# Two-block attention visits, four score banks and a three-bank product ring in a fused LayerNorm, attention and expert-FFN kernel

**Profiler page.** How to read it: one execution, slowest core, us unless ns; L and a number is a source line. 1 busy time by engine, 2 the same in 40 slices (tenths; PEclk the granted TensorE clock), 3 DMA queues, 4 the chain that set the end, 5 groups by cost and what they waited for, 6 DMA issues and landing times.

```text
span 4562.6 us, 64204 instructions; the slowest of 8 cores (4535.5 to 4562.6 us)
## 1 busy us (share of the span) xinstructions
PE 4192.8 (92%) x19730; PEld 1757.6 (39%) x19730; DVE 2138.7 (47%) x3388; ACT 1592.5 (35%) x2001; POOL 1432.2 (31%) x1395
## 2 busy tenths in 40 slices
PE   6899889999978999999977998899999899999998
PEld 3343333443423444444433433334434344444443
DVE  5654444555544444445554533334454444444445
ACT  2213444333333333333322134343333333333332
POOL 1213443333033333333201134433330433333330
PEclk9999999999989999999988999999999999999999
DMA  7875355666735455555656653445456445555443
GB/s 147 156 121 115 69 89 92 118 111 107 156 82 108 86 96 109 106 103 99 122 138 123 119 104 65 98 74 109 100 114 139 84 93 109 109 102 102 92 101 106
DMA packets 207186, 487.22 MB, mean 107 GB/s; under 512 B 39176, under 2 KB 43400, under 8 KB 205328
## 3 DMA queue, kind: packets, MB, share of 16 engines
q0 software_dynamic: 114944, 272.75, 40.1%
q1 hardware_dynamic: 91920, 210.38, 14.5%
HBM read 697.01 MB, written 58.72 MB: 166 GB/s over the span
## 4 chain that ended last, share of the span: by engine, by line
PE 79%; DMA 8%; ACT 4%; issue 3%; DVE 3%; POOL 2%; SPq 1%; DVEq 0%; ACTq 0%; POOLq 0%
PE pF L620 34%; PE pF L730 31%; DMA out<-xt 4%; PE pV L694 4%; PE pS L679 4%; DMA xt<-x 3%; ACT X L842 2%; PE pF L653 2%; ACT L818 1%; POOL acc L450 1%; PE pS L705 1%; PE pS L564 1%; ACT hl L818 1%; PE pS L570 1%; PE pV L570 1%
## 5 line engine op out<-in xcount | busy, mean ns | idle before, releaser
L620 PE MATMUL pF<-xn,W 128*128 128x512 bf16 x8192 | 1813.5, 381 | 9.9 <-ACT h L796 9.9
L1084 DVE TENSOR_TENSOR y<-pF,y 128x512 f32<-128x512 f32 x1728 | 1182.5, 690 | 934.7 <-PE pF L730 820.2
L796 ACT ACTIVATE h<-pF,b1s 128x512 bf16<-128x512 f32 x1024 | 697.1, 687 | 1318.0 <-PE pF L620 1315.8
L620 PEld LDWEIGHTS pF<-xn,W 128*128 128x128 bf16 x8192 | 785.6, 98 | 953.5 <-issue 34.7
L730 PE MATMUL pF<-W,h 128*128 128x512 bf16 x4096 | 1000.8, 381 | 4.1 <-DVE y L1084 3.7
L454 POOL TENSOR_TENSOR acc<-acc,X 128x1024 f32<-128x1024 f32 x384 | 816.9, 2127 | 337.1 <-ACT X L842 326.9
L842 ACT ACTIVATE X<-pS 128x1024 bf16<-128x1024 f32 x512 | 524.3, 1024 | 956.3 <-PE pS L681 408.9
L730 PE MATMUL pF<-W,hs 128*128 128x512 bf16 x3072 | 771.8, 388 | 18.1 <-DVE y L1084 18.1
L409 POOL DMA_DIRECT2D W<-w x512 | 276.3, 540 | 1511.2 <-PE pF L620 1468.1
L1008 DVE TENSOR_TENSOR hs<-h 128x512 bf16<-128x512 bf16 (+1 forms) x192 | 98.6, 514 | 1023.5 <-ACT h L796 1023.5
L730 PEld LDWEIGHTS pF<-W,h 128*128 128x128 bf16 x4096 | 370.8, 98 | 504.3 <-issue 112.7
(11 more groups left out here) (123 smaller groups left out, 2103.1 us busy)
## 6 DMA issues: line engine op xcount, KB each, us to landing
W<-w POOLq DMA_DIRECT2D x512, 256.0 KB, 4.4
W<-w POOLq DMA_DIRECT2D x208, 512.0 KB, 6.9
W<-w2s SPq DMA_DIRECT2D x192, 512.0 KB, 6.3
w2s<-W SPq DMA_DIRECT2D x64, 512.0 KB, 7.8
xt<-x SPq DMA_DIRECT2D x64, 256.0 KB, 4.0
out<-xt SPq DMA_DIRECT2D x64, 256.0 KB, 3.9
xt<-x SPq DMA_DIRECT2D x24, 512.0 KB, 10.2
qws<-qw POOLq DMA_DIRECT2D x32, 256.0 KB, 4.4
```

What stands on the lines that cost most here:

```text
L620: mm = e.matmul(F[r % 4], W1[:, u, cc, :], xn[half][:, cc, ts * 512:(ts + 1) * 512], start=(cc == 0), stop=(cc == 7))
L796: e.activation(out=h[:, u, ts * 512:(ts + 1) * 512], in_=F[RG[gc, i] % 4], func=AF.Gelu, bias=b1[:, uh * 8 + u, e_i:e_i + 1]).then_inc(s_h, 1)
L1084: e.tensor_tensor(out=yt, in0=F[RP[gc, s] % 4], in1=b2bc[:, dh, :] if c == 0 and prod in FIRST else yt, op=ALU.add).then_inc(s_y, 1)
```

**Timings so far.**

| | before |
|---|---|
| median of three runs | 4554.77 us |
| the profiled execution's own time | 4564.18 us |
| its span, slowest core (of 4535.5 to 4562.6 us) | 4562.6 us |
| TensorE busy | 4192.8 us (92%) |
| VectorE busy | 2138.7 us (47%) |
| ScalarE busy | 1592.5 us (35%) |
| GpSimd busy | 1432.2 us (31%) |
| granted TensorE clock, mean, core 1 | 0.974 |

**Reference program.**

```python
xn = layernorm(x)                                   # x: 16 x 2048 x 1024
q = xn @ q_w.T + q_b
xd = depthwise_conv3_stride2(xn) + conv_b           # 1024 keys for 2048 queries
k, v = xd @ k_w.T + k_b, xd @ v_w.T + v_b           # 16 heads of 64
s = softmax(q k.T / 8) v @ out_w.T + out_b
logits = xn @ gate_w.T + gate_b                     # 8 experts, top 1
norm_g = g / (g + 1e-6)                             # g: the top gate
h = gelu(xn @ w1[e] + b1[e])                        # all 8 experts, hidden 2048
y = sum_e (h @ w2[e] + b2[e]) * norm_g
out = x + s * silu(y)
```

**Patch.** A visit now takes two key blocks: four score banks (2048 columns of `pS`) are filled, exponentiated by one ScalarE instruction, and consumed by two value pairs at the next visit. Values have one bank, `pV`, which ScalarE copies to `Vs` when a job ends. The product ring has three banks in place of four, and the order of products is changed to fit. The denominators move from the product phase to the gate phase of the next chunk (after its groups 3 and 7), and their inverse becomes a VectorE `reciprocal`. GpSimd still adds all exponents, for each job into its own half of `acc`. In odd passes the two-job chunk is chunk 8, not chunk 0. Layer norm is spread over more chunks (`LN1` in the gate phase, `LN2` in the product phase), convolution and output groups have new places, and loads of `x` and of keys are issued earlier. The core of the diff:

```diff
-SLOT1 = [1, 4, 7, 10, 13, 16, 19, 22]
-SLOT2 = [1, 2, 4, 5, 7, 8, 10, 11, 13, 14, 16, 17, 20, 22, 23, 25]
-LAST = {1: 25, 2: 27}
-DEN0 = 19
-VISIT = {0: {}, 1: {s: k for k, s in enumerate(SLOT1)}, 2: {s: k for k, s in enumerate(SLOT2)}}
+VISIT = {0: {}, 1: {1: 0, 7: 1, 13: 2, 19: 3},
+         2: {1: 0, 4: 1, 7: 2, 10: 3, 13: 4, 16: 5, 19: 6, 22: 7}}
+LAST = 25
+DENI = [3, 7]
...
-ORDER = [(P1, 0), (P1, 1), (P2, 0), (P2, 1), (P6, 0), (P6, 1), (P7, 0), (P7, 1),
-         (P5, 0), (P5, 1), (P4, 0), (P4, 1), (P3, 0), (P3, 1)]
+BANKS = [[(P2, 0), (P1, 0), (P6, 0), (P5, 0), (P3, 0), (P1, 3), (P6, 3), (P5, 3), (P3, 3), (P2, 3)],
+         [(P2, 1), (P1, 1), (P6, 1), (P5, 1), (P3, 1), (P7, 0), (P4, 0), (P7, 1), (P4, 1)],
+         [(P2, 2), (P1, 2), (P6, 2), (P5, 2), (P3, 2), (P7, 2), (P4, 2), (P7, 3), (P4, 3)]]
+ORDER = [BANKS[s % 3][s // 3] for s in range(28)]
 OPENS = (P1, P2, P7)
 WSLOT = {P1: 0, P2: 1, P3: 2, P5: 3, P6: 4, P7: 5, P4: 6}
 DEST = {P1: (0, 0), P2: (0, 0), P6: (1, 0), P7: (1, 1), P5: (1, 1), P4: (1, 0), P3: (0, 1)}
-FIRST = (P1, P6, P7, P3)
...
-LNB = {1: 8, 2: 12, 17: 16, 18: 20, 33: 24, 34: 28}
+LN1 = {1: {0: 10}, 2: {0: 14}, 17: {0: 16}, 18: {0: 18}, 19: {0: 20}, 20: {0: 22},
+       33: {0: 24, 1: 26}, 34: {0: 30}}
+LN2 = {0: 8, 1: 12, 33: 28}
+LNI = [7, 13]
+XLOAD = {(0, "top"): 8, (0, 12): 10, (1, "top"): 12, (1, 12): 14, (16, 4): 16, (17, 1): 18,
+         (18, 1): 20, (19, 1): 22, (32, 4): 24, (33, "top"): 26, (33, 1): 28, (33, 12): 30}
 XT_NEED = [8, 16, 24, 32]
-CONV0 = {0: (0, 3), 1: (3, 6)}
+XN_DONE = [8 + 2 * sum(1 for g in LN1 for i in LN1[g] if g <= gc)
+           + 2 * sum(1 for g in LN2 if g < gc) for gc in range(NGC)]
+CONV1 = {0: (0, 3), 1: (3, 6), 2: (6, 8), 33: (1, 3), 34: (4, 8)}
+CONV2 = {32: {12: (0, 0)}, 33: {20: (0, 3)}}
+for g_ in (2, 34):
+    CONV2[g_] = {s_: (1, n_) for n_, s_ in enumerate((2, 6, 10, 14, 18))}
 
...
-        pS = ps("pS", [128, 1024], F32)
-        pV0 = ps("pV0", [128, 512], F32)
-        pV1 = ps("pV1", [128, 512], F32)
-        pF = [ps(f"pF{i}", [128, 512], F32) for i in range(4)]
+        pS = ps("pS", [128, 2048], F32)
+        pV = ps("pV", [128, 512], F32)
+        pF = [ps(f"pF{i}", [128, 512], F32) for i in range(3)]
         F = [t[:, :] for t in pF]
-        M = [pS[:, 0:512], pS[:, 512:1024], pV0[:, :], pV1[:, :]]
...
-            def sums(n, kc):
-                e.wait_ge(s_ex, 8 * n + kc + 1)
-                if kc == 1:
+            def sums(n, v, j):
+                m = 4 * n + v
+                s = 2 * (m % 2)
+                e.wait_ge(s_ex, m + 1)
+                if v == 0:
                     if n > 0:
-                        e.wait_ge(s_sp, 2 * n)
-                    e.tensor_tensor(out=acc[:, :], in0=X[:, 0, :], in1=X[:, 1, :],
-                                    op=ALU.add).then_inc(s_sum, 1)
+                        e.wait_ge(s_sp, 2 * (n - j))
+                    if n % 16 < 12 and n > 0:
+                        for k in range(4):
+                            e.wait_ge(s_st[k], 16 * 4 * (n // 16))
+                    if n % 32 < 12:
+                        e.wait_ge(s_kv, 32 * (n // 32 + 1))
+                    e.tensor_tensor(out=acc[:, j, :], in0=X[:, s, :], in1=X[:, s + 1, :],
+                                    op=ALU.add).then_inc(s_sum[j], 1)
                 else:
-                    e.wait_ge(s_sum, 7 * n + kc - 1)
-                    e.tensor_tensor(out=acc[:, :], in0=acc[:, :], in1=X[:, kc % 2, :],
-                                    op=ALU.add).then_inc(s_sum, 1)
+                    for k in range(2):
+                        e.wait_ge(s_sum[j], SUMB[n] + 2 * v - 1 + k)
+                        e.tensor_tensor(out=acc[:, j, :], in0=acc[:, j, :], in1=X[:, s + k, :],
+                                        op=ALU.add).then_inc(s_sum[j], 1)
 
...
             def ring_free(r):
-                if r >= 4:
-                    kind, v = RUSER[r - 4]
+                if r >= 3:
+                    kind, v = RUSER[r - 3]
                     e.wait_ge({"h": s_h, "q": s_q, "y": s_y}[kind], v)
 
...
                 p, c = gc // NCHK, gc % NCHK
                 b, half = p // 2, p % 2
                 nj = NJOB[gc]
-                pend = gc > 0 and NJOB[gc - 1] > 0
+                pend = NJOB[gc - 1] if gc > 0 else 0
+
+                def denominators(n, j):
+                    e.wait_ge(s_sp, 2 * (n + 1))
+                    e.wait_ge(s_ex, 4 * JB[gc])
+                    for d in range(2):
+                        e.matmul(M[j][0:64, :], ones[:, 0:64], hl[j][:, d, 0:512],
+                                 start=(d == 0), stop=(d == 1))
+                        mm = e.matmul(M[j][64:128, :], ones[:, 0:64], hl[j][:, d, 512:1024],
+                                      start=(d == 0), stop=(d == 1))
+                    mm.then_inc(s_den, 1)
+
                 for i in range(16):
                     u, ts = group(gc, i)
...
+                    if gc in LN1 and i in (LNI[0], LNI[0] + 1) or \
+                            gc in LN1 and 1 in LN1[gc] and i in (LNI[1], LNI[1] + 1):
+                        second = i >= LNI[1]
+                        T = LN1[gc][int(second)] + i - LNI[int(second)]
+                        e.wait_ge(s_b2v, 2)
+                        e.wait_ge(s_ex, 4 * JB[gc])
+                        e.wait_ge(s_fa, 16 * p)
+                        transposes(T)
+                    for j in range(pend):
+                        if i == DENI[j]:
+                            denominators(JB[gc] - pend + j, j)
+                    if c == 0 and p > 0 and i < 10:
+                        o_group(p - 1, 6 + i)
                 for j in range(nj):
...
-                def scores(k):
-                    n, kc = JB[gc] + k // 8, k % 8
+                def scores(v):
+                    n = JB[gc] + v // 4
                     g = n // 2
-                    m = 8 * JB[gc] + k
-                    if k == 0:
+                    m = 4 * JB[gc] + v
+                    if v == 0:
                         e.wait_ge(s_k, 16 * (b + 1))
                         e.wait_ge(s_v, 16 * (b + 1))
-                        e.wait_ge(s_xe, [16, 24, 32, 32][p] if c > 2 else XT_NEED[p])
+                        e.wait_ge(s_xe, XN_DONE[gc])
                         e.wait_ge(s_fa, 16 * p)
                         if c == 13:
                             e.wait_ge(s_gv, 9 * p + 1)
                         if pend:
-                            e.wait_ge(s_rb, 2 * JB[gc] - 1)
-                    if nj == 2 and k == 12:
-                        e.wait_ge(s_rb, 2 * JB[gc] + 1)
-                    if kc == 0:
+                            e.wait_ge(s_rc, JB[gc])
+                    if v % 4 == 0:
                         e.wait_ge(s_q, n + 1)
                         e.wait_ge(s_kp[g % 2], 16 * (g // 2 + 1))
                     if m > 0:
                         e.wait_ge(s_ex, m)
-                    ks = slice(kc * 128, (kc + 1) * 128)
-                    e.matmul(pS[:, 0:512], kp[g % 2][0:64, ks],
-                             q[0:64, n % 2, :], start=True, stop=True)
-                    e.matmul(pS[:, 512:1024], kp[g % 2][64:128, ks],
-                             q[64:128, n % 2, :], start=True, stop=True).then_inc(s_sc, 1)
-
-                def values(k):
-                    n, kc = JB[gc] + k // 8, k % 8
+                    for k in range(2):
+                        kc = 2 * (v % 4) + k
+                        ks = slice(kc * 128, (kc + 1) * 128)
+                        e.matmul(M[2 * k], kp[g % 2][0:64, ks],
+                                 q[0:64, n % 2, :], start=True, stop=True)
+                        mm = e.matmul(M[2 * k + 1], kp[g % 2][64:128, ks],
+                                      q[64:128, n % 2, :], start=True, stop=True)
+                    mm.then_inc(s_sc, 1)
+
+                def values(v):
+                    n = JB[gc] + v // 4
                     g = n // 2
-                    pv = PV[n % 2]
-                    if kc == 0:
-                        if n >= 2:
-                            e.wait_ge(s_ao, n - 1)
+                    m = 4 * JB[gc] + v
+                    if v % 4 == 0:
+                        e.wait_ge(s_ve, n)
                         e.wait_ge(s_vp[g % 2], 16 * (g // 2 + 1))
-                    e.wait_ge(s_ex, 8 * n + kc + 1)
-                    st, sp_ = kc == 0, kc == 7
-                    e.matmul(pv[0:64, :], vpp[g % 2][:, kc, 0:64],
-                             X[:, kc % 2, 0:512], start=st, stop=sp_)
-                    e.matmul(pv[64:128, :], vpp[g % 2][:, kc, 64:128],
-                             X[:, kc % 2, 512:1024], start=st, stop=sp_).then_inc(s_av, 1)
-
-                def denominators(n, exps):
-                    e.wait_ge(s_sp, 2 * (n + 1))
-                    e.wait_ge(s_ex, exps)
-                    if c == 13:
-                        e.wait_ge(s_gv, 9 * p + 1)
-                    for d in range(2):
```

(188 more changed lines are left out.)

347 lines of the change are left out of this document (172 added, 175 removed).

**Forecast.** TensorE, busy 92% of the span, was taken to bound the kernel, short of waits and interrupting attention matmuls. 4555 - 250 - 20 - 70 + 45 = 4260, less about 20 for the tail: 4240 us, range 4175 to 4320.

**After the run.** Faster: a run takes 9.2% less time than it did.

The kernel after takes 4137.96 us against 4554.03 us for the kernel before on the same chip: a ratio of 0.9085 (95% interval 0.9069 to 0.91), 416 us less.

What follows compares the result with a forecast made beforehand.

Steps and rivals of the forecast that it cites:

- The visits: Attention visits between product groups: two blocks in one visit, 1.24 us replacing 1.52, 256 visits saving about 70 us.
- The four waits: TensorE's four waits holding most of its idle time: all move off the path, 250 of 305 us back.
- transposes on the layer norm: TensorE's transposes wait 105.2 us behind layer norm; spreading it over more chunks and transposing later moves this off the path.
- values on the exponents: Value matmuls wait 101.9 us for ScalarE's 1.02 us exponents, often covered by one product group; three groups will cover them.
- first scores on the inverse: A chunk's first scores wait 71.3 us behind the Ln/Exp inverse; a VectorE reciprocal in the gate phase removes this.
- one key load: TensorE waits 26.2 us on a key load; loading keys a chunk ahead moves it off the path.
- What gets tighter: New stalls in the product phase, from GpSimd's additions and the three-bank product ring, add 45 us to the time.
- the product ring of three banks: Product groups: VectorE delays over about 1.7 us reach TensorE, from layer norm, convolution and final sums; costs 20 to 30 us.
- late exponents and first denominators: Two-job chunks: GpSimd's fourteen additions, 30 us beside some 34 us of product phase, cost 15 to 20 us in twelve chunks.
- The clock: Product matmuls after long waits run slower, 2.77 us for eight instead of 1.89; about 20 us should return.
- The tail: Final tail of the kernel: most output groups now run inside the last chunk, about 20 us less.

**Why the prediction was wrong.**

The prediction was 4240 us (4175 to 4320); the kernel takes 4138, below the range. The direction and the largest term, the waits, were right. Two steps failed most: 45 us were added for stalls that the change was said to bring, and hardly any came on top of the waits already counted; and the half clock behind the waits was priced at 20 us, where 58 are measured. The visits were priced at 70 us and brought 90. With the 45 left out, and 58 and 90 us in place of 20 and 70, the same sum gives 4137 us.

**What brought the gain.** TensorE stopped waiting. Its idle time fell from 369.8 to 91.8 us, 278 of the 426.6 us between the two profiles, and with the waits went the half clock behind them, worth 58 us more. The remaining 91 us are fewer interruptions of the product groups by attention matmuls. Put into the kernel before with its one-block visits, a second buffer for GpSimd's running sum, denominators inverted later by VectorE, later transposes and results in buffers of their own brought it to 4371 us, 184 us less. The other 233 us are read from the traces, which are 241 us apart: from that kernel to the changed one, TensorE's idle time falls by 125 us (values on exponents 83 to 14, transposes on layer norm 87 to 33) and the loss to half clock by 25, and some 90 are the visits. The spread of the layer norm over more chunks was not tried alone; the six chunks that held it before take 480 us together with the four parts and 406 us in the changed kernel, while three chunks at the ends of passes, which took other work, grew by 16 (medians of the eight cores).

**The four waits (transposes on the layer norm, values on the exponents, first scores on the inverse, one key load): 250 of 305 us back.** Right: 304.6 became 47.1, 257 us. But for two of them the cause or the remedy named was not the one that counted, so the number is in part luck.

**Why the values waited.** The prediction said that one product group does not cover a 1.02 us exponent. That holds for 56 waits of 0.41 us, 23 of the 102 us. It was the wrong cause for the costly part. The twelve waits of 4.69 us, 56 of the 102, came from GpSimd's one buffer: the second job's sum could not begin until VectorE had split the first job's, and ScalarE and TensorE stood behind it. A second buffer alone took 70 us off (4489 us) and left 63 us of short waits. The profile named ScalarE, which had itself waited 5.75 us for GpSimd, which had waited 5.65 us for VectorE. The change gives each job its own half of the sum's buffer, and so removed this too, though the prediction gave it no price.

**The key load.** The prediction credited its going to keys loaded a chunk ahead. Storing results from buffers of their own, with the keys loaded as before, removed it entirely and took 45 us off: the load had stood behind stores in its queue. The change has both; the stores alone sufficed.

**What gets tighter: 45 us.** This term failed. The prediction added 20 to 30 us for the product ring of three banks in place of four and 15 to 20 for late exponents and first denominators. With three banks product groups waited 17.5 us for VectorE, with four 21.8: 14.7 of those had been one wait at a pass's last outputs, whose going outweighed the smaller ring. With four banks and results in buffers of their own the wait was 7.3 us, so the smaller ring, with the layer norm and convolution moved beside it, cost about 10 us. Late exponents and first denominators cost 14.2 and 0.8 us; the 14.2 are within the 47 us left above, so they were counted twice.

**The clock: 20 us.** Mis-sized, 58 us measured. The prediction took the half clock from one wait of 4.69 us and a few more like it; the mean clock of 0.974 over the whole span of 4562.6 us already said that some 240 us ran at half clock. Every wait of 4.6 us or more was followed by such a stretch: layer norm, ends of passes and two-job chunks alike.

**The visits: 70 us.** Mis-sized. Two blocks cost 1.19 us, not 1.24, in place of 1.52 for two single ones; cutting the visits of the changed kernel in two again cost 0.35 us a visit in chunks without waits, 90 us in all. An interruption costs about 0.33 us at both lengths. A pair of attention matmuls as wide as a product, at a product's pace, takes 0.216 us (four products in 0.864); 0.76 us for a one-block visit less two pairs, and 1.19 less four, come out alike. The Trainium skill, "TensorEngine Tiling (Array Packing)", section "Key Properties", says that changing the tiling mode drains TensorE. The trace agrees in where the surcharge sits: by the starting times of a one-block visit 0.10 us beyond the matmuls' pace pass at the change from products to values, 0.12 from values to scores and 0.10 from scores back to products. That it is a drain that takes this time, no run here shows.

**The tail: 20 us.** Over-sized: the last chunk and what follows it fell from 102.5 to 93.7 us, 9 us. The output groups inside the last chunk still take their matmuls' time (TensorE busy 80.9 and 80.5 us); only the waits went.

In sum, by the two profiles: 278 us of idle time (the four waits 257, the rest smaller ones and the tail), 58 of clock, 91 of visits. The predicted terms for the same were 225, 20 and 70.

**What to carry to other kernels.**

Follow a wait back past the engine that the profile names: ScalarE was named for 102 us whose costly half came from one buffer between GpSimd and VectorE, two engines further on. Count the clock with the waits: one less the mean granted clock, times the span, bounds what the half clock can have cost (119 us here), and of this only the part in which TensorE worked was lost (64 us). A wait removed where the next instruction is one short group away comes back as the next wait (17 of 71 us here), so give the follower room as well. And where short matmuls of another shape interrupt long groups, do two of them at each stop.

**What the hardware showed that was not expected.**

- A stop of full-height products for half-width and half-height pairs (128x64, then 64x128) cost about 0.33 us beyond the pairs' own time, for two pairs and for four.
- After waits of 4.69 us TensorE worked for some microseconds at 1.2 GHz (eight product matmuls in 2.77 us, where 1.90 is usual); the waits of 1.5 us, one in each one-job chunk of the kernel before, left the granted clock at 1.00.
- VectorE's reciprocal of 128 x 512 f32 from PSUM took 3.36 us, 4.9 times an addition of that shape (0.69 us).
